# A one-layer language-model tower on one core: TensorE's softplus sum of the next head put first in its step

## The chip, the cores and the metric

The kernel runs on one core of one Trainium2 chip. The metric is the device time of one execution in microseconds, the median of three runs.

## The reference

For 8 sequences of 1024 tokens it looks up embeddings of width 512 (with trained additions to 64 rows), normalizes them, and applies a state-space layer and a sparse feed-forward layer. Cut to what matters here:

```python
ssm_params = x @ Wx                                   # B (128), C (128), delta_bias (32 heads)
gate = sigmoid(x @ Wg + bg)
delta = softplus(delta_bias[..., :, None] + B_ssm[..., None, :])   # 32 heads x 128 states
h[t] = exp(delta[t] * A) * h[t-1] + delta[t]**2       # scan over 1024 tokens
y = einsum('blhn,bln->blh', h, C_ssm)
out = ((y + x * Dp) * gate) @ Wo                      # then residual and layer norm
# feed-forward on the top 128 tokens of each sequence: gelu(fx @ W1 + b1) @ W2 + b2
```

All of it is fp32; the large products are split in high and low parts.

## The kernel before

Every engine runs its own hand-written program, and semaphores alone tie them together. `passes` calls each engine's `one(b, ...)` for b = -2 to 9; a pass is 32 steps, h = 0 to 31, one for each head. Pass b holds four jobs at once, switched by flags: `ssm` is the state-space scan of sequence b (b = 0 to 7), `pre` the embedding, projections and gate of sequence b + 1 (its 8 tiles start at steps 1, 4, 7, ... 22, `pre_step`), `post` the output projection of sequence b - 1 (tiles start at steps 6, 9, ... 27, `post_step`), `ffn` the router and feed-forward of sequence b - 2. Passes 2 to 6 have all four and are called full passes below; pass 0 has `pre` and `ssm`, pass 1 lacks `ffn`, pass 7 lacks `pre`.

One head goes through the engines like this. TensorE adds this head's delta bias to B in PSUM (`next_z`, L615 to L631): z of the 1024 tokens stands in the two banks of `ps_z`, the only copy, and the step to the next head is two matmuls (L629) that add the difference between the two heads' biases onto what is there. So the matmuls of head h + 1 wait until ScalarE has read head h (`s_zr`). ScalarE does four activations of 128x1024 for each head: exp of z (L495), the square for the head before (L449), ln (L504), exp of delta times A for the head before (L454). VectorE scans (L916) two steps later. Each four heads (a group) TensorE contracts the states with C in two halves (`contract`, L633 to L644, 16 fp32 matmuls each, two records each): half 0 at steps with h % 4 == 2, half 1 one step later. VectorE picks each half's result out of `ps_y` (L941, L946), and half 1 waits for the pick of half 0.

In a step TensorE's program goes, in order: contraction half 0 (h % 4 == 2); the transposes of a new `pre` tile into `ps_x` (L659, h = 1, 4, ... 22), which ScalarE rounds to `xt_hi` (L515) and VectorE completes to `xt_lo` (L960); the transposes of the tile's projection into `ps_p` (L667, L669, h = 4, 7, ... 25), which ScalarE evacuates (L537, L539); `next_z(h + 1)`; then `post`'s transposes (L683, read by `yt_hi`, L522), contraction half 1, the split products (L610, with the gate's bias at L701), and the feed-forward: broadcast of logits (L718), sums (L723, L728), first layer (L748, in chunks at steps 13, 15, 17, 19, read by `hid`, L551) and second layer (L755, steps 21 to 28). The Gelu (L587, with two table loads) follows the last `hid` in step 20 of ScalarE. At the end of a pass VectorE makes `db_parts` (L923, L924), for which the next pass's first z waits. `next_z(0)` stands before the loop.

ScalarE's order in a step is exp, square, ln, decay, then `xt_hi`, `yt_hi`, the copies of `pre`, the gate, `hid`, and the small layer-norm activations, of which L560 waits for VectorE's L990.

Of the kernel before, what the change touches and what calls it, by code (L numbers as in the profile page):

```python
# [13 lines left out]
H, N = 32, 128  # L14
# [50 lines left out]
def build(nc, ids, W, delta_t, train_row, train_col, Wx, Wg, bg, Wo, A_t, Dp, Wr, br, W1, b1_t, W2, b2, out):  # L65
# [7 lines left out]
    with ctx:  # L73
# [131 lines left out]
        def wait(eng, s, value):  # L205

            if value > 0:
                eng.wait_ge(s, value)
# [388 lines left out]
        def _(pe):  # L597
# [16 lines left out]
            def one(b, pre=False, ssm=False, before=False, post=False, ffn=False):  # L614
                def next_z(h):  # L615

                    if h == 0:
                        wait(pe, s_pe, TILES * (b + 1))
                        wait(pe, s_zr, H * b)
                        for half in range(2):  # L620
                            pe.matmul(ps_z[:, half, :], ident[:, :], br_raw[:, DM * half:DM * half + DM],
                                      start=True, stop=True,
                                      skip_group_check=True).then_inc(s_seed, 1)
                        wait(pe, s_dbl, b + 1)
                    else:
                        wait(pe, s_zr, H * b + h)
                    for half in range(2):
                        low = 2 * H * half
                        pe.matmul(ps_z[:, half, :], head_sel[low:low + 2 * H, h:h + 1].broadcast_to([2 * H, P]),  # L629
                                  db_parts[low:low + 2 * H, :], start=False, stop=True, tile_position=(low, 0),  # L630
                                  skip_group_check=True).then_inc(s_z, 1)  # L631
# [14 lines left out]
                if ssm:  # L646
                    next_z(0)
                for h in range(H):
                    g, left = h // GROUP - 1, h % GROUP
                    if left == 2 and (ssm if g >= 0 else before):  # L650
                        contract(b if g >= 0 else b - 1, g % GROUPS, 0)
# [9 lines left out]
                    if pre:  # L661
                        for t in range(TILES):
                            n = TILES * (b + 1) + t
                            if h == pre_step(t) + 3:
# [4 lines left out]
                                last = pe.matmul(ps_p[low:low + 2 * H, 2 * P:3 * P], proj[:, 2 * N:PROJ], ident[:, :],  # L669
                                                 start=True, stop=True, tile_position=(0, low))  # L670
                                last.then_inc(s_pb, 1)
                    if ssm and h + 1 < H:
                        next_z(h + 1)
                    if post:
                        for t in range(TILES):
                            n = TILES * (b - 1) + t
# [33 lines left out]
                    if ffn:  # L710
# [25 lines left out]
                        for c in range(CHUNKS):  # L736
                            if h == chunk_step(c):
# [18 lines left out]
                                last.then_inc(s_ff, 1)  # L756

            passes(pe, one)


# [340 lines left out]
```

## Time and profile before

| what | value |
|---|---|
| time, median of 3 runs (range) | 1754.23 us (1752.33 to 1756.89) |
| profiled execution, its own time | 1755.05 us |
| its span, first to last instruction | 1753.3 us |
| VectorE busy | 1408.8 us (80%) |
| ScalarE busy | 1351.5 us (77%) |
| TensorE matmuls busy | 1332.0 us (76%) |
| pass 5, 1010 to 1204 us (194 us): VectorE, ScalarE, TensorE | 172.64, 168.58, 161.77 us |

The passes with a scan start with their first z at 108.8 us (pass 0), about 261.7 (1), 425 (2), 620 (3), 813 (4), 1009 (5), 1204 (6), 1398 (7) and end at about 1567. All five full passes last 193 to 197 us and repeat the same order of waits. No engine is busy all the time: the question in each stretch is which engine runs without idle time there, and who waits for it.

### The profile page before, as it was taken

The numbers are of one execution on the slowest core, as the hardware profiler recorded it, in microseconds if no ns is written. First come the engines' busy times: TensorE is split into PE (matmuls) and PEld (weight loads), VectorE is DVE, ScalarE is ACT, GpSimd is POOL, SyncE is SP. The second block draws the span as 40 slices with busy tenths as digits, with TensorE's granted clock in tenths as the row PEclk, the third lists the DMA queues.
The fourth block names the chain that finished last, engine by engine and source line by source line (L and its number), as shares of the span: only waits on it lengthen the run. The fifth ranks groups of instructions, "written<-read, shape, count | busy, mean of one in ns | idle before, by whom it ended". The sixth has DMA issues, their size and how long they took to land.

```text
span 1753.3 us, 25574 instructions
## 1 busy us (share of the span) xinstructions
PE 1332.0 (76%) x9282; PEld 929.0 (53%) x9282; DVE 1408.8 (80%) x2027; ACT 1351.5 (77%) x1921; POOL 638.2 (36%) x427
## 2 busy tenths in 40 slices
PE   1868758885698858986798778996798748767836
PEld 1645535553576536853576446753576326535524
DVE  6437778998997889878997889878997988797440
ACT  0469999998789978998789878988799887971201
POOL 3433124553444352534353453444343222323300
PEclk9988868997899979997899979997899867877968
DMA  4322113333345442654254443654254413553725
GB/s 140 108 95 69 49 49 109 127 126 122 109 129 184 139 145 90 199 169 137 93 167 142 154 139 102 201 156 139 79 182 157 141 57 95 164 165 110 257 68 139
DMA packets 140673, 228.06 MB, mean 130 GB/s; under 512 B 18240, under 2 KB 51520, under 8 KB 140516
## 3 DMA queue, kind: packets, MB, share of 16 engines
q1 hardware_dynamic: 128436, 205.02, 35.8%
q0 software_dynamic: 12080, 21.15, 4.7%
q8 instruction: 74, 1.21, 0.3%
q14 instruction: 83, 0.68, 0.1%
HBM read 156.74 MB, written 86.11 MB: 139 GB/s over the span
## 4 chain that ended last, share of the span: by engine, by line
DVE 38%; PE 26%; ACT 22%; issue 11%; DMA 2%; SPq 1%; POOL 0%; DVEq 0%; ACTq 0%; POOLq 0%
DVE states L916 14%; ACT u L495 5%; ACT u L454 4%; PE ps_t L610 4%; PE ps_f L748 4%; PE ps_b L610 4%; ACT states L449 4%; DVE one_hot L878 3%; PE ps_p L610 3%; PE ps_z L629 2%; DVE one_hot L875 2%; DVE picked L941 2%; PE ps_y L640 2%; PE ps_f L755 2%; DVE y L946 2%
## 5 line engine op out<-in xcount | busy, mean ns | idle before, releaser
L916 DVE TENSOR_TENSOR_SCAN states<-u,states 128x1024 f32<-128x1024 f32 x256 | 625.0, 2442 | 28.8 <-ACT u L454 28.5
L629 PE MATMUL ps_z<-db_parts,head_sel 64*128 64x512 f32 x512 | 145.5, 565 | 203.0 <-ACT u L495 170.0
L454 ACT ACTIVATE u<-u,a_t 128x1024 f32<-128x1024 f32 x256 | 293.3, 1146 | 0.3
L495 ACT ACTIVATE u<-ps_z 128x1024 f32<-128x1024 f32 x256 | 260.3, 1017 | 41.5 <-PE ps_z L629 37.5
L504 ACT ACTIVATE u<-u 128x1024 f32<-128x1024 f32 x256 | 270.1, 1055 | 0.3
L449 ACT ACTIVATE states<-u 128x1024 f32<-128x1024 f32 x256 | 270.3, 1056 | 0.0
L409 POOL TENSOR_TENSOR q_xd<-q_xd,y 128x512 f32<-128x512 f32 x56 | 85.8, 1533 | 432.3 <-DMA q_xd<-skip 411.9
L629 PEld LDWEIGHTS ps_z<-db_parts,head_sel 64*128 64x128 f32 x512 | 53.5, 206 | 294.9 <-ACT u L495 215.6
L399 POOL TENSOR_TENSOR xn<-xn,dp_row 128x512 f32<-128x512 f32 x64 | 107.4, 1678 | 269.4 <-PE ps_x L659 269.1
L640 PE MATMUL ps_y<-states,b_and_c 128*32 128x128 f32 x4096 | 160.9, 305 | 43.7 <-DVE picked L941 30.1
L640 PEld LDWEIGHTS ps_y<-states,b_and_c 128*32 128x32 f32 x4096 | 120.3, 121 | 90.6 <-issue 65.4
L417 POOL TENSOR_TENSOR q_h<-q_h,x 128x512 f32<-128x512 f32 x60 | 98.6, 1645 | 129.7 <-DVE x L1020 129.6
L755 PE MATMUL ps_f<-ffn_w,hid 128*128 128x512 f32 x256 | 125.5, 621 | 7.5 <-ACT hid L587 6.3
L381 POOL DMA_INDIRECT emb<-adapted,row_i x64 | 90.8, 1419 | 102.7 <-DMA emb<-W,id_i 81.8
L748 PE MATMUL ps_f<-fxt,ffn_w 128*128 128x128 f32 x1024 | 123.6, 280 | 5.1 <-ACT hid L551 4.0
L748 PEld LDWEIGHTS ps_f<-fxt,ffn_w 128*128 128x128 f32 x1024 | 120.9, 196 | 8.9 <-issue 7.8
L960 DVE TENSOR_TENSOR xt_lo<-ps_x,xt_hi 128x512 fp32r<-128x512 f32 x64 | 44.1, 689 | 101.3 <-ACT xt_hi L515 101.1
L610 PE MATMUL ps_t<-wg_hi,xt_hi 128*128 128x512 f32 x256 | 119.8, 468 | 0.0
L610 PE MATMUL ps_b<-wo_hi,yt_hi 128*128 128x512 f32 x240 | 106.0, 441 | 10.6 <-DVE yt_lo L967 10.6
L610 PE MATMUL ps_t<-wg_hi,xt_lo 128*128 128x512 f32 x256 | 111.6, 436 | 0.0
L610 PE MATMUL ps_p<-wx_hi,xt_hi 128*128 128x320 f32 x256 | 96.1, 375 | 19.1 <-DVE xt_lo L960 19.0
L610 PE MATMUL ps_t<-wg_lo,xt_hi 128*128 128x512 f32 x256 | 110.3, 431 | 0.0
(186 smaller groups left out, 2848.5 us busy)
## 6 DMA issues: line engine op xcount, KB each, us to landing
ffn_w<-W SPq DMA_DIRECT2D x128, 512.0 KB, 4.7
embedded<-emb SPq DMA_DIRECT2D x64, 256.0 KB, 3.4
skip<-xn SPq DMA_DIRECT2D x64, 256.0 KB, 2.7
gates<-gate SPq DMA_DIRECT2D x64, 256.0 KB, 2.4
q_gate<-gates SPq DMA_DIRECT2D x64, 256.0 KB, 4.6
normed<-x SPq DMA_DIRECT2D x64, 256.0 KB, 4.5
q_h<-embedded SPq DMA_DIRECT2D x60, 256.0 KB, 2.8
out<-q_h SPq DMA_DIRECT2D x60, 256.0 KB, 2.6
```

The lines of the kernel that those rows point to most:

```text
L399: pool.tensor_tensor(xn[:, t % 2, :], xn[:, t % 2, :], dp_row[:, :], ALU.mult).then_inc(s_xd, 1)
L417: pool.tensor_tensor(h_rows(t, b), h_rows(t, b), x2[:, t % 2, :], ALU.add).then_inc(s_base, 1)
L449: act.activation(x[:, h // GROUP % 2, h % GROUP, :], u[:, i % RING, :], ACT.Square).then_inc(s_xa, 1)
L454: act.activation(u[:, i % RING, :], u[:, i % RING, :], ACT.Exp, scale=a_t[:, h:h + 1]).then_inc(s_a, 1)
L495: act.activation(now, z, ACT.Exp).then_inc(s_zr, 1)
L504: act.activation(now, now, ACT.Ln, bias=1.0).then_inc(s_d, 1)
L610: last = pe.matmul(psum, lhs[:, k, :], rhs[:, k, :], start=(k == 0 and j == 0), stop=(k == KC - 1 and j == 2 and not more))
L629: pe.matmul(ps_z[:, half, :], head_sel[low:low + 2 * H, h:h + 1].broadcast_to([2 * H, P]), db_parts[low:low + 2 * H, :], start=False, stop ...
L640: last = pe.matmul(ps_y[BLK * q:BLK * q + BLK, P * j:P * j + P], cs[c % 2][:, BLK * k:BLK * k + BLK], x[:, g % 2, :, BLK * k:BLK * k + BLK ...
L748: last = pe.matmul(ps_f[:, col:col + P], w[:, k, P * f:P * f + P], fxt[:, k, :], start=(k == 0), stop=(k == KC - 1))
L755: last = pe.matmul(ps_f[:, :], hid[:, f, :], w[:, j, :], start=(f == 0), stop=(f == FT - 1))
L916: dve.tensor_tensor_scan(s, u[:, i % RING, :], s, 0.0, ALU.mult, ALU.add).then_inc(s_scan, 1)
```

## The change

`next_z(h + 1)` moves from behind the projection's transposes to the top of TensorE's step. Nothing else changes: the same instructions, semaphores and counts, and no other engine's program is touched.

```diff
                 for h in range(H):
+                    if ssm and h + 1 < H:
+                        next_z(h + 1)
                     g, left = h // GROUP - 1, h % GROUP
                     if left == 2 and (ssm if g >= 0 else before):
                         contract(b if g >= 0 else b - 1, g % GROUPS, 0)
...
                                 last.then_inc(s_pb, 1)
-                    if ssm and h + 1 < H:
-                        next_z(h + 1)
                     if post:
```

## Rows read from the trace of the kernel before

**Rows 1.** The view of waits: engine, line, waited for: total, times, longest.
```profile
ACT rstd L560 <- DVE mv L990: 73.3, 19, 31.3
PE ps_z L629 <- ACT u L495: 170.0, 96, 6.4
ACT xt_hi L515 <- PE ps_x L659: 45.0, 24, 4.0
ACT u L495 <- PE ps_z L629: 37.5, 22, 4.7
```

**Rows 2.** Timeline, TensorE, pass 5, steps 13 to 16 (start, length, instruction, [idle]).
```profile
1086.68 0.60 PE L659 MATMUL ps_x<-ident,xn 128*128 128x128 f32 x4
...
1087.42 0.43 PE L669 MATMUL ps_p<-ident,proj 128*64 128x128 f32 x2
1088.68 0.50 PE L629 MATMUL ps_z<-db_parts,head_sel 64*128 64x512 f32 x2 [0.82 <-ACT u L495]
...
1108.18 0.60 PE L659 MATMUL ps_x<-ident,xn 128*128 128x128 f32 x4
```

**Rows 3.** Timeline, ScalarE, pass 5, step 16.
```profile
1108.81 0.60 ACT L515 ACTIVATE xt_hi<-ps_x 128x512 fp32r<-128x512 f32 x1 [0.92 <-PE ps_x L659]
```

**Rows 4.** Busy time by stretch: PE, PEld, DVE, ACT, POOL, clock, DMA, GB/s.
```profile
1088.60:1108.80 20.20, 20.12 (x181) 16.88 (x181) 18.33 (x21) 19.22 (x30) 9.21 (x7) 1.00 0.62 202
```

**Rows 5.** Timeline, TensorE, pass 5, step 19.
```profile
1125.32 0.50 PE L629 MATMUL ps_z<-db_parts,head_sel 64*128 64x512 f32 x2 [0.17 <-ACT u L495]
1125.75 1.08 PE L640 MATMUL ps_y<-states,b_and_c 128*32 128x128 f32 x32
...
1129.65 3.73 PE L748 MATMUL ps_f<-fxt,ffn_w 128*128 128x128 f32 x32
```

**Rows 6.** Timeline, ScalarE, pass 5, step 20.
```profile
1133.60 1.14 ACT L551 ACTIVATE hid<-ps_f,b1s 128x128 f32<-128x128 f32 x4
```

**Rows 7.** Timeline, TensorE, pass 5, steps 6 and 7.
```profile
1044.66 0.80 PE L629 MATMUL ps_z<-db_parts,head_sel 64*128 64x512 f32 x2 [2.94 <-ACT u L495]
1045.39 1.11 PE L683 MATMUL ps_b<-ident,q_gate 128*128 128x128 f32 x4
...
1051.66 0.66 PE L659 MATMUL ps_x<-ident,xn 128*128 128x128 f32 x4
```

**Rows 8.** Timeline, ScalarE, pass 5, steps 6 and 7.
```profile
1047.44 0.59 ACT L522 ACTIVATE yt_hi<-ps_b 128x512 fp32r<-128x512 f32 x1
...
1053.28 0.58 ACT L515 ACTIVATE xt_hi<-ps_x 128x512 fp32r<-128x512 f32 x1
```

**Rows 9.** Timeline, VectorE, pass 5, xt_lo of tile 2.
```profile
1053.89 0.69 DVE L960 TENSOR_TENSOR xt_lo<-ps_x,xt_hi 128x512 fp32r<-128x512 f32 x1
```

**Rows 10.** Busy time by stretch, columns as in rows 4, in passes 5 and 4.
```profile
1044.60:1050.80 6.20, 6.14 (x17) 4.73 (x18) 6.10 (x12) 6.17 (x10) 0.00 (x0) 0.50 0.07 25
...
849.60:852.80 3.20, 3.08 (x10) 2.35 (x11) 3.13 (x8) 3.20 (x5) 0.00 (x0) 0.50 0.01 0
```

**Rows 11.** Busy time by stretch, columns as in rows 4, in pass 5.
```profile
1054.00:1062.60 8.60, 5.71 (x41) 4.19 (x30) 8.20 (x19) 8.44 (x11) 2.36 (x2) 1.00 0.44 152
1169.20:1203.90 34.70, 23.56 (x188) 13.06 (x186) 34.17 (x43) 29.88 (x39) 17.73 (x10) 0.91 0.38 128
```

**Rows 12.** Timeline, TensorE, pass 5, step 10.
```profile
1071.27 1.93 PE L640 MATMUL ps_y<-states,b_and_c 128*32 128x128 f32 x32
```

**Rows 13.** Timeline, ScalarE, pass 5, step 10.
```profile
1074.28 0.60 ACT L515 ACTIVATE xt_hi<-ps_x 128x512 fp32r<-128x512 f32 x1 [3.10 <-PE ps_x L659]
```

**Rows 14.** Timeline, ScalarE, pass 5, step 27.
```profile
1175.11 1.02 ACT L495 ACTIVATE u<-ps_z 128x1024 f32<-128x1024 f32 x1 [0.94 <-PE ps_z L629]
```

**Rows 15.** Timeline, ScalarE, pass 7, step 11.
```profile
1458.15 1.02 ACT L495 ACTIVATE u<-ps_z 128x1024 f32<-128x1024 f32 x1 [4.68 <-PE ps_z L629]
```

**Rows 16.** Timeline, VectorE, pass 7, steps 11 and 12.
```profile
1457.42 0.69 DVE L941 TENSOR_TENSOR picked<-ps_y,diag 128x512 f32<-128x512 f32 x1 [0.23 <-PE ps_y L640]
...
1462.18 0.69 DVE L1011 TENSOR_TENSOR q_h<-q_h,ps_b 128x512 f32<-128x512 f32 x1 [1.15 <-PE ps_b L610]
```

## The prediction

> **What bounds the kernel now.** I read the busy shares first: VectorE 80%, ScalarE 77%, TensorE 76%, so none is the bound of the whole, and all full passes are alike. Then the view of waits. It has one row for the change and one against it. ScalarE's exp waits for z 37.5 us in all, in 22 places, while TensorE waits for exp before its z 170.0 us in 96 places, and `xt_hi` waits for the transposes 45.0 us in 24 places [rows 1]. So z is mostly early; what TensorE does ahead of z is, in part, done in time in which it waits anyway, and the transposes are what ScalarE more often waits for. Last the timelines of the three engines side by side, to see in each stretch who runs without idle time. In a full pass that changes hands: VectorE from about step 7 to 10; TensorE from z of head 14 to the transposes of step 16 (20.12 us busy of 20.20 [rows 4]); TensorE again in step 19 to the last chunk of the first layer; ScalarE over the Gelu; TensorE in steps 21 to 24; VectorE from step 25 to the end (34.17 of 34.70 us [rows 11]; the rest is gaps of under 0.1 us).
>
> **What the change does.** It adds and removes no instruction, moves no DMA and touches no queue but TensorE's; SP and GpSimd wait for other things. (SP loads weights when a chunk is used, so these loads shift with TensorE, and four slots cover them; no wait of L748 or L755 for weights is among the rows of waits.) It matters only in steps with something ahead of z: in a full pass 15 of 31 (h = 1, 2, 4, 6, 7, 10, 13, 14, 16, 18, 19, 22, 25, 26, 30), in pass 7 the eight contraction steps. The wait for exp now stands at the head of TensorE's queue, and behind it contraction half 0, the tile's transposes, and all later work of the step. Two prices follow. (a) Where TensorE came to z early, the work ahead of it filled the wait; now it comes behind the wait and pushes the rest of the step back by its whole length. (b) Where TensorE came late, the work behind z comes one z later: 0.43 us from the start of z to that of the next work [rows 5], 0.73 at the low clock [rows 7]; z comes earlier by the length of what it passes.
>
> **Steps 13 to 16, (a) and (b).** In step 13 the transposes run from 1086.68 to 1087.85, 1.17 us, and then TensorE idles 0.82 us until exp is done at 1088.6 [rows 2]. After the change z starts at the same time and the 1.17 us come behind it. From there TensorE has no idle time [rows 4] up to the transposes of step 16 at 1108.18 [rows 2], and `xt_hi` waits 0.92 us for just these [rows 3]. In step 16 z moves ahead of them too: +0.43. Together 1.17 + 0.43 = 1.6 us later, on ScalarE, which has no slack left there since it was waiting. Contraction half 0 of step 14 comes 1.6 us later too; its pick on VectorE then starts about 0.6 us later, which VectorE can afford, since it waits for `xt_hi` of step 16 afterwards. 5 full passes x 1.6 = **8.0 us**.
>
> **Step 19, (a).** TensorE idles 0.17 us before z [rows 5], with transposes like those of step 13 ahead of it. They come behind z: contraction half 1, output projection and the last chunk of the first layer follow without idle time. The chunk ended at 1129.65 + 3.73 = 1133.38 [rows 5], and `hid` started at 1133.60 behind ScalarE's decay [rows 6], 0.2 us after the chunk was ready. With the 1.17 us of the same transposes (step 13's [rows 2]) it starts 1.17 - 0.2 = 1.0 us later, and with it table loads, Gelu and exp of head 21, for which both other engines then wait. 5 x 1.0 = **5.0 us**.
>
> **Step 6, (a).** TensorE did contraction half 0 while exp of head 6 waited for the layer-norm statistics, idled 2.94 us more, and woke at the low clock: z 0.80, `post`'s transposes 1.11, granted clock 0.50 for the next 6.2 us in pass 5 (3.2 us in pass 4) [rows 7, 10]. Now the contraction stands between z and these transposes. At the low clock it takes 1.93 us [rows 12], 1.08 at the full one [rows 5]. The transposes ended at 1046.50 and would end 1.86 us (1.93 less the overlap) later, at 1048.36; `yt_hi` started at 1047.44 [rows 8]: +0.92. The tile's `xt_hi` at 1053.28 [rows 8] had its transposes at 1051.66 to 1052.32 [rows 7], which come 0.97 + 0.43 later (half of the 1.93 us, since the low stretch ends at its own time), at 1053.7: covered by the +0.92. VectorE takes `xt_lo` at 1053.89 [rows 9], with no idle time before it and next to none until it hands over the router's sums at 1062.6 (8.20 busy of 8.60 us, small gaps [rows 11]), so it passes the delay on to TensorE. Three full passes have the long low stretch, two the short one, where part of the transposes is fast again and I take 0.6: 3 x 0.92 + 2 x 0.6 = **4.0 us**. Bounds: 0 (VectorE has hidden slack) and 5 x 1.0.
>
> **Step 10, (b).** TensorE is late, `xt_hi` waits 3.10 us [rows 13] behind contraction and transposes at the low clock [rows 12]. z goes ahead at up to 0.73 us; 0.3 us of it is slack of VectorE's or is shared with the z that stood before the next copies. About 0.45 in four passes, nothing in pass 3, where ScalarE waits for VectorE right after: **1.8 us**, bounds 0 and 3.6.
>
> **Steps at nothing, with their cover.** Steps 1 and 2: TensorE waits 0.6 us longer and ScalarE's copies shift by it; ScalarE then idles in step 5 for the statistics (most of L560's 73.3 us [rows 1]). Step 4: the transposes wait for `xn` in either order. Step 7 is inside the sum of step 6. Step 18: the contraction 0.43 us later meets a pick that VectorE comes to just then. Step 22: `xt_hi` 0.43 later, but z of head 24 is TensorE's own work, on which exp waits. Steps 25 and 30: a busy ScalarE and VectorE. If one of these covers is gone, it costs 0.43 us x 5 = 2 us. Passes 0 and 1: ScalarE has hardly any idle time but at their start, and TensorE waits for it every few steps (most of the 96 waits [rows 1] are there, in pass 7 and before untouched steps): 0. Pass 8 and later have no z.
>
> **What is gained.** Step 26: z of head 27 passes the contraction, and exp, which waited 0.94 us [rows 14], starts up to 0.94 earlier. But VectorE is without idle time from step 25 until `db_parts`, on which the next pass starts [rows 11]: worth nothing, x 5; at most 4.7 us. Pass 7, step 10: exp idled 4.68 us for z [rows 15], which would come 1.9 us earlier. But the pick waited for the contraction, now 0.7 us later, and the next thing VectorE waits for is the output projection [rows 16], which TensorE reaches at the same time in either order: 0. Step 14 of pass 7 gains 0.3 us. Exp's waits at the start of passes are for `db_parts` and stay.
>
> **The sum.** 8.0 + 5.0 + 4.0 + 1.8 - 0.3 = 18.5 us against the profiled execution's own 1755.05: 1773.6. That execution is 0.8 us over the median of 1754.23, so the median becomes **1773 us**, 1.1% slower.
>
> **A rule that bears on step 6.** The idle time before z of head 7 grows from 2.94 to about 4 us, since the contraction no longer breaks it. The trace shows the clock granted at 0.50 after such a gap [rows 7, 10]. The Trainium skill (TensorE: Matmul & The Clock Gate, section on HAM oscillation) says the same of gaps in general, that work after a long one runs at half the clock, and would have the change lose more than the sum has. That is the third rival.
>
> **The rivals.**
> - *Only the TensorE-bound stretches pay.* VectorE has slack in steps 7 to 10 after all, so the 4.0 and 1.8 us are absorbed: 1754.2 + 8.0 + 5.0 - 0.3 = 1767. Speaks for it: the gaps in 8.20 of 8.60 us. Chance 0.15.
> - *Faster: z is what exp waits for.* If the tail of a pass is ScalarE's and not VectorE's, step 26 brings 0.94 x 5 = 4.7 us and pass 7 up to 1.9 + 0.3; if the delays of (a) are at the same time covered, 1754.2 - 6.9 = 1747. It decides at whether `db_parts` and `hid` come from VectorE and TensorE (the trace says so) or from ScalarE. Against it: 34.17 of 34.70 us [rows 11]. Chance 0.05.
> - *The clock.* In each full pass one more stretch like that of pass 4, 3.2 us at 0.50 [rows 10], falls where TensorE is the bound; each costs half of it: 5 x 1.6 = 8 us more, 1781. Against it: the stretch that costs most is at clock 1.00 and almost without a gap [rows 4]. Chance 0.10.
> - *Nothing.* The waits hide each other, or the new order does not reach the engine as written: 1754. Against it: TensorE's stretches without idle time in steps 13 to 16 and 19. Chance 0.10.
> - *The forecast:* 0.60, its own range 1768 to 1779.
>
> **Range and chances.** 1760 to 1783 takes in the forecast, the first rival and the clock, and leaves out nothing and faster. A measurement tells 0.3%, 5.3 us, from no change: under 1749 is faster (0.05), up to 1759.5 the same (0.11, the fourth rival and what little of the first falls short of it), the rest, 0.84, slower.
>
> **What would show it.** Right: TensorE's idle time before z in steps 13 and 19 stays as it was, with L667 and L669 behind z; `xt_hi` of step 16 waits about 2 us instead of 0.92; `hid` of step 20, which waited for nothing, waits about 1 us for L748; in step 6 `yt_hi` waits about 0.9 us for L683; full passes take 3.3 to 4 us more each, passes 0, 1 and 7 the same. Exp's 37.5 us of waits for z fall by some 7 us, to no use. Wrong: full passes of 193 to 197 us as before, or `xt_hi`'s 45.0 us unchanged.

## The result, and the profile after

| | before | after |
|---|---|---|
| median of the runs, made side by side | 1755.56 us | 1792.8 us |
| ratio of after to before | | 1.0206, 95% interval 1.0188 to 1.0225 |
| profiled execution's own time | 1755.05 us | 1792.25 us |
| its mean granted TensorE clock | 0.858 | 0.839 |

The change makes the kernel 2.1% slower; 1773 (1760 to 1783) had been forecast. The direction was right, the size was half of what came. In the code after the change the transposes stand two lines lower (L661, L669, L671 for L659, L667, L669).

First the head of the page of the kernel after and four rows of its view of waits, columns as in [rows 1]:

```profile
span 1790.5 us, 25574 instructions
PE 1351.0 (75%) x9282; PEld 943.5 (53%) x9282; DVE 1401.1 (78%) x2027; ACT 1354.7 (76%) x1921; POOL 610.7 (34%) x427
```

```profile
PE ps_z L629 <- ACT u L495: 211.0, 117, 6.4
ACT hid L551 <- PE ps_f L748: 58.3, 20, 6.7
ACT xt_hi L515 <- PE ps_x L661: 53.2, 25, 3.9
ACT u L495 <- PE ps_z L629: 31.1, 11, 4.3
```

TensorE does the same instructions and is busy 1351.0 us where it was 1332.0: 19 us of the same work at a lower clock. Its wait for exp ahead of z rose from 170.0 us in 96 places to 211.0 in 117 [rows 1]: what used to fill it now stands behind it. ScalarE's exp waits less for z, as forecast, 37.5 to 31.1 us, and it bought nothing.

**Where the 37 us are.** The starts of exp (L495) cut both traces at the same heads. In pass 5 of the kernel before, heads 13, 17 and 21 start at

```profile
1087.61 1.02 ACT L495 ACTIVATE u<-ps_z 128x1024 f32<-128x1024 f32 x1
...
1111.58 1.05 ACT L495 ACTIVATE u<-ps_z 128x1024 f32<-128x1024 f32 x1
...
1139.27 1.02 ACT L495 ACTIVATE u<-ps_z 128x1024 f32<-128x1024 f32 x1
```

and in pass 5 of the kernel after the same three at

```profile
1112.92 1.02 ACT L495 ACTIVATE u<-ps_z 128x1024 f32<-128x1024 f32 x1
...
1140.15 1.05 ACT L495 ACTIVATE u<-ps_z 128x1024 f32<-128x1024 f32 x1
...
1170.36 1.02 ACT L495 ACTIVATE u<-ps_z 128x1024 f32<-128x1024 f32 x1
```

From head 13 to 17 that is 23.97 before and 27.23 after, +3.26; from 17 to 21 it is 27.69 and 30.21, +2.52. The same subtraction for every full pass, summed over the five:

| from exp of head to exp of head | forecast | after minus before, us |
|---|---|---|
| 0 to 7 (step 6) | +4.0 | +4.3 |
| 7 to 13 (step 10) | +1.8 | +3.8 |
| 13 to 17 | +8.0 | +16.3 (3.23, 3.23, 3.31, 3.26, 3.30) |
| 17 to 21 | +5.0 | +12.6 (2.50 to 2.52 each) |
| 21 to 27 | gain of step 26, then lost | -7.7 |
| 27 to the next pass | takes it back | +3.6 |
| passes 0, 1, 7 and the ends | -0.3 | +4.3 |

The two stretches of steps 13 to 20 hold 28.9 of the 37.2 us and 15.9 of the 18.7 that the forecast is short by. The timeline of the kernel after, TensorE, pass 5, steps 13 and 19, shows what stands there now:

```profile
1113.99 0.57 PE L629 MATMUL ps_z<-db_parts,head_sel 64*128 64x512 f32 x2 [1.80 <-ACT u L495]
1114.49 1.11 PE L661 MATMUL ps_x<-ident,xn 128*128 128x128 f32 x4
1115.40 0.63 PE L669 MATMUL ps_p<-ident,proj 128*128 128x128 f32 x2
1115.96 0.69 PE L671 MATMUL ps_p<-ident,proj 128*64 128x128 f32 x2
1116.58 0.80 PE L610 MATMUL ps_b<-wo_hi,yt_hi 128*128 128x512 f32 x1
...
1153.87 0.50 PE L629 MATMUL ps_z<-db_parts,head_sel 64*128 64x512 f32 x2 [1.34 <-ACT u L495]
1154.31 0.66 PE L661 MATMUL ps_x<-ident,xn 128*128 128x128 f32 x4
1155.64 1.94 PE L640 MATMUL ps_y<-states,b_and_c 128*32 128x128 f32 x32
1157.51 0.80 PE L610 MATMUL ps_b<-wo_hi,yt_hi 128*128 128x512 f32 x1
```

The idle time ahead of z grew from 0.82 to 1.80 us in step 13 [rows 2] and from 0.17 to 1.34 in step 19 [rows 5]: the transposes of 1.17 us no longer fill it. Behind it the same instructions are slow: transposes 1.11 us where step 19 shows 0.66, contraction half 1 1.94 us for 1.08, the first matmul of the split product 0.80 for 0.50 in the kernel before. The busy time by stretch of the kernel after has the clock (columns as in [rows 4]):

```profile
1112.20:1113.90 1.70, 0.00 (x0) 0.00 (x0) 1.70 (x2) 1.67 (x5) 0.00 (x0) 1.00 0.14 49
1114.30:1117.70 3.40, 3.40 (x13) 2.35 (x12) 1.06 (x4) 3.40 (x7) 0.00 (x0) 0.50 0.93 234
1117.70:1136.70 19.00, 19.00 (x175) 15.75 (x173) 15.60 (x18) 15.58 (x24) 9.37 (x7) 1.00 0.52 179
1155.20:1158.60 3.40, 3.40 (x37) 2.41 (x38) 1.33 (x2) 3.36 (x7) 3.26 (x4) 0.51 0.00 0
```

1.70 us with no matmul; then 3.40 us, busy throughout, at half the clock (1.2 GHz); then 19 us at the full one without idle time. The stretch that was at 1.00 from z of step 13 on [rows 4] now begins with a slow piece. Step 19 has one too, which begins 1.4 us behind its z. All five full passes have both pieces, each of 3.4 us. Nothing behind them has room. On ScalarE, pass 5:

```profile
1071.87 0.60 ACT L522 ACTIVATE yt_hi<-ps_b 128x512 fp32r<-128x512 f32 x1 [0.86 <-PE ps_b L683]
...
1123.75 1.15 ACT L551 ACTIVATE hid<-ps_f,b1s 128x128 f32<-128x128 f32 x4 [1.65 <-PE ps_f L748]
...
1137.38 0.60 ACT L515 ACTIVATE xt_hi<-ps_x 128x512 fp32r<-128x512 f32 x1 [2.38 <-PE ps_x L661]
...
1164.68 1.14 ACT L551 ACTIVATE hid<-ps_f,b1s 128x128 f32<-128x128 f32 x4 [2.42 <-PE ps_f L748]
```

`yt_hi` of step 6 waits 0.86 us (0.92 forecast). The delay behind step 13 reaches ScalarE in two parts: `hid` of step 14, which had waited for nothing, waits 1.65 us, and `xt_hi` of step 16 2.38 instead of 0.92 [rows 3]. `hid` of step 20 [rows 6] waits 2.42 us where 1.0 was forecast.

### The profile page after: what moved, and what is told of

The parts are those of the page before. It is cut to its first block, busy times and chain, and to the rows that moved or that the text cites. A ratio compares the mean times of both kernels' runs of the same rounds, so it can differ in the third digit from the quotient of the medians.

```text
span 1790.5 us, 25574 instructions
## 1 busy us (share of the span) xinstructions
PE 1351.0 (75%) x9282; PEld 943.5 (53%) x9282; DVE 1401.1 (78%) x2027; ACT 1354.7 (76%) x1921; POOL 610.7 (34%) x427
## 4 chain that ended last, share of the span: by engine, by line
DVE 32%; PE 30%; ACT 24%; issue 12%; DMA 1%; SPq 1%; POOL 0%; DVEq 0%; POOLq 0%; ACTq 0%
DVE states L916 12%; ACT u L495 6%; PE ps_f L748 5%; PE ps_t L610 4%; ACT u L454 4%; ACT states L449 4%; PE ps_b L610 4%; PE ps_y L640 3%; PE ps_z L629 3%; DVE one_hot L878 3%; PE ps_p L610 3%; DVE one_hot L875 2%; PE ps_f L755 2%; DVE picked L941 2%; ACT u L504 2%
## 5 line engine op out<-in xcount | busy, mean ns | idle before, releaser
L629 PE MATMUL ps_z<-db_parts,head_sel 64*128 64x512 f32 x512 | 150.3, 568 | 245.3 <-ACT u L495 211.0
L495 ACT ACTIVATE u<-ps_z 128x1024 f32<-128x1024 f32 x256 | 260.4, 1017 | 35.0 <-PE ps_z L629 31.1
L399 POOL TENSOR_TENSOR xn<-xn,dp_row 128x512 f32<-128x512 f32 x64 | 98.4, 1537 | 289.4 <-PE ps_x L661 289.1
L640 PE MATMUL ps_y<-states,b_and_c 128*32 128x128 f32 x4096 | 173.0, 321 | 27.3 <-DVE picked L941 26.1
L640 PEld LDWEIGHTS ps_y<-states,b_and_c 128*32 128x32 f32 x4096 | 128.6, 127 | 64.5 <-issue 57.1
L381 POOL DMA_INDIRECT emb<-adapted,row_i x64 | 86.9, 1358 | 102.9 <-DMA emb<-W,id_i 81.8
L610 PE MATMUL ps_b<-wo_hi,yt_hi 128*128 128x512 f32 x240 | 109.9, 458 | 10.6 <-DVE yt_lo L967 10.6
L941 DVE TENSOR_TENSOR picked<-ps_y,diag 128x512 f32<-128x512 f32 x128 | 86.5, 676 | 36.3 <-PE ps_y L640 31.4
```

What stands on the lines that cost most here:

```text
L495: act.activation(now, z, ACT.Exp).then_inc(s_zr, 1)
L610: last = pe.matmul(psum, lhs[:, k, :], rhs[:, k, :], start=(k == 0 and j == 0), stop=(k == KC - 1 and j == 2 and not more))
L640: last = pe.matmul(ps_y[BLK * q:BLK * q + BLK, P * j:P * j + P], cs[c % 2][:, BLK * k:BLK * k + BLK], x[:, g % 2, :, BLK * k:BLK * k + BLK ...
L941: dve.tensor_tensor(picked[:, :].rearrange(v, c=BLK), ps_y[:, :].rearrange(v, c=BLK), diag32[:, :].unsqueeze(1).broadcast_to([P, DM // BLK ...
```

## The experiments

Each starts from the kernel before unless it says otherwise. "13 to 17" and "17 to 21" are the exp-to-exp differences against before, as in the table above, pass by pass.

**z first in steps 13 and 19 alone.**

```diff
                 for h in range(H):
+                    first = ssm and pre and ffn and h in (13, 19)
+                    if first:
+                        next_z(h + 1)
...
-                    if ssm and h + 1 < H:
+                    if ssm and h + 1 < H and not first:
                         next_z(h + 1)
```

> z first only in steps 13 and 19 of the five full passes, elsewhere as before. Theory (the clock): the transposes that filled TensorE's wait now stand behind it, the idle time of 0.8 and 0.2 us grows to 1.8 and 1.3 us, the granted clock falls to 0.50 behind it, and both together cost 3.2 us (steps 13 to 16, less 0.4 since z of step 16 stays behind its transposes) and 2.5 us in each full pass, some 26 us in five, of which the tail of the pass gives back up to 1.5 each: 1774 to 1782. Rival (displacement alone): 1.17 + 1.0 us in each of five passes, 1766, at a full clock in these stretches.

Measured: 1772.19 against 1754.44 us, 1.011 (1.0084 to 1.0135). That lies between what the two theories gave, since the clock fell in only three of the ten places. 13 to 17: 1.18, 2.67, 2.72, 2.70, 1.17. 17 to 21: 1.00 in all five. The busy time by stretch of this kernel behind z of step 13, passes 2 to 6 (in passes 2 and 6 from z on, in the others from where the clock falls, 0.6 to 0.8 us behind z):

```profile
506.22:509.62 3.40, 3.40 (x18) 2.50 (x19) 1.69 (x6) 3.40 (x5) 0.00 (x0) 1.00 0.90 278
703.70:707.10 3.40, 3.40 (x12) 2.36 (x11) 0.82 (x2) 3.40 (x8) 1.37 (x2) 0.51 0.53 184
901.70:905.10 3.40, 3.40 (x12) 2.45 (x12) 0.60 (x1) 3.40 (x7) 0.36 (x1) 0.50 0.88 302
1099.70:1103.10 3.40, 3.40 (x12) 2.45 (x12) 0.58 (x2) 3.40 (x7) 0.01 (x1) 0.50 0.94 296
1298.28:1301.70 3.42, 3.42 (x18) 2.52 (x19) 0.03 (x1) 3.42 (x5) 1.31 (x2) 1.00 0.61 183
```

This one trace holds both theories side by side. Where the clock stayed at 1.00 (passes 2 and 6) the cost is 1.17 and 1.18, the length of the two groups of transposes (1.17). Where it fell to 0.50 the cost is 1.5 more, and 18 matmul records fit into the stretch at the full clock, 12 at the low one. Step 19, never low here, costs the 1.0 us of the forecast, five times.

**The whole change, with the wait filled again.** All z first, and in steps 13 and 19 the same transposes are also done once more ahead of z. The real ones stay behind, so the displacement stays, and only TensorE's idle time shrinks.

```diff
+                    first = ssm and h + 1 < H
+                    if first and pre and ffn and h in (13, 19):
+                        for t in range(TILES):
+                            n = TILES * (b + 1) + t
+                            if h == pre_step(t):
...
+                                for k in range(KC):
+                                    pe.transpose(ps_x[:, P * k:P * k + P], xn[:, t % 2, P * k:P * k + P], ident[:, :])
+                            if h == pre_step(t) + 3:
...
+                    if first:
+                        next_z(h + 1)
```

> z first everywhere, as in the changed kernel, but in steps 13 and 19 of the full passes the same transposes are also done once more ahead of z (the later ones write the same values again), so that TensorE's wait is filled as before the change. The displacement stays, the long idle time goes. Theory (the clock): the granted clock stays at 1.00 behind these z, steps 13 to 16 cost 1.6 and step 19 about 1.0 us a pass, some 3.1 us a pass less than in the changed kernel: 1775 to 1780. Rival (the delay has another cause, such as VectorE's pick or hid's wait): 1790 to 1794 as with the change, since all of its work stands where it stood.

Measured: 1774.86 us, 1.011 (1.0084 to 1.0137), 17.9 us less than the kernel after with more work in it. 13 to 17: 1.73 to 1.75 in all five; 17 to 21: 0.96 to 0.97. From its timeline on TensorE, pass 5, step 13, and its busy time by stretch from there and from z of step 19:

```profile
1104.85 0.50 PE L629 MATMUL ps_z<-db_parts,head_sel 64*128 64x512 f32 x2 [0.67 <-ACT u L495]
1105.28 0.66 PE L677 MATMUL ps_x<-ident,xn 128*128 128x128 f32 x4
```

```profile
1104.85:1108.25 3.40, 3.40 (x18) 2.50 (x19) 1.70 (x6) 3.40 (x5) 0.00 (x0) 1.00 0.94 242
1143.20:1150.00 6.80, 6.78 (x67) 5.47 (x67) 3.97 (x5) 6.76 (x10) 5.25 (x4) 1.00 0.22 82
```

With 0.67 and 0.02 us of idle time in place of 1.80 and 1.34 the clock stays at 1.00 in all ten places, and the segments are those of the forecast (1.6 and 1.0). So the other 1.5 us of each place are the clock and not the order. The mean granted clock doesn't tell this: it is 0.843 here and 0.839 in the kernel after, since the low stretches of all other steps count in it too. Without the clock's part in these ten places the whole change takes 1774.9 us, within 2 us of the 1773 that had been forecast. That is luck in part: from head 21 to the next pass this kernel is 4.4 us shorter in all, and passes 0, 1, 7 and the ends are 4.1 us longer, where the forecast had 0 and -0.3.

**The whole change but for steps 13 and 19.**

```diff
+                    first = ssm and h + 1 < H and not (pre and ffn and h in (13, 19))
```

> z first in every step but 13 and 19 of the full passes. Theory: what is left is steps 6, 10, 16 and the start of passes 1 and 2: 1755 + 4 + 4 + 2 + 3 = 1768, 1762 to 1772; with the run that moves z in steps 13 and 19 alone its excess adds up to the whole 37 us, within some 5 us given back in the tails. Rival (the loss is spread over all steps): above 1775.

Measured: 1764.81 us, 1.0063 (1.0039 to 1.0087). 13 to 17 is +0.57 (the z of step 16, above all, comes ahead of its transposes), 17 to 21 is 0, and no place in steps 13 or 19 is at the low clock. The excess of 10.4 us and the 17.8 of the two steps alone make 28.2, not 37.2. The parts don't add up, since the number of places at the low clock differs: 10 of 10 in the whole change, 3 of 10 in the two steps alone. Seven places at 1.5 us are 10.5, about the 9 that are missing.

**z first in steps 6 and 10 alone, and in the steps that should gain.**

```diff
+                    first = ssm and pre and ffn and h in (6, 10)
```

> z first only in steps 6 and 10 of the five full passes. Theory of the prediction: in step 6 the contraction stands behind z at the low clock and yt_hi comes 0.9 us later (three passes) or 0.6 (two), in step 10 z delays the transposes by about 0.45 us: 5.8 us in all, 1758 to 1763. Rival (VectorE absorbs it): 1753 to 1757.

Measured: 1760.32 against 1755.53 us, 1.003 (1.0013 to 1.0046). Exp of head 0 to 7, pass by pass: 1.59, 0.98, 0.08, 0.98, 1.23, together 4.9 for the 4.0 of the forecast. The whole excess, 4.8 us, agrees with the 5.8 for both steps; the segment from head 7 to 13 (+1.3 here) differs by more than step 10's 1.8 us between traces of kernels that leave it alone, so that term can't be told on its own.

```diff
+                    first = ssm and h + 1 < H and (not pre or (ffn and h in (22, 26)))
```

> z first only in steps 22 and 26 of the full passes and in all steps of pass 7, the places where exp waits for z. Theory: exp of head 27 starts 0.9 us earlier, and the next pass starts no earlier, since VectorE makes db_parts; pass 7 changes by less than 1 us: 1752 to 1757, and the segment from step 24 to 27 is 0.9 us shorter, the one behind step 31 as much longer. Rival (exp's waits for z are on the path): 5 x 0.9 + 2 = 6.7 us faster, 1748.

Measured: 1753.19 us, 0.9991 (0.9971 to 1.001). Exp of head 27 comes 1.0 us earlier in all five full passes, and behind head 31 0.93, 1.75, 1.31 and 1.35 us are given back (in the last full pass -0.37). A gain in front of a VectorE without idle time [rows 11] is none.

**Is it the length of the idle time?** In the kernel before, z of step 13 is held up until ScalarE has finished the square that follows exp as well. No work is moved. (Below, this is "the late z".)

```diff
                     if ssm and h + 1 < H:
+                        if pre and ffn and h == 13:
+                            wait(pe, s_xa, H * b + h)
                         next_z(h + 1)
```

> The kernel before in its order, the transposes ahead of z, but in step 13 of the full passes z waits for ScalarE's next activation too (the square behind exp), some 0.95 us longer. The idle time before z grows from 0.8 to 1.8 us as in the changed kernel, and no work is moved. Theory (the length of the idle time brings the clock down): steps 13 to 17 cost 0.95 us where the granted clock stays 1.00 and 2.4 us where it falls to 0.50 for one stretch, which it does in most of the five passes: 1762 to 1768. Rival (the clock fell for what is issued, not for the idle time): 0.95 x 5 = 4.7 us, 1759, at clock 1.00.

Measured: 1761.39 us, 1.0032 (1.0014 to 1.0049). 13 to 17: 0.94 to 0.97 in all five, which is the late z itself. From its timeline on TensorE and its busy time by stretch, pass 5:

```profile
1094.47 0.50 PE L629 MATMUL ps_z<-db_parts,head_sel 64*128 64x512 f32 x2 [1.76 <-ACT states L449]
```

```profile
1092.70:1094.40 1.70, 0.00 (x1) 0.00 (x0) 1.67 (x3) 1.70 (x3) 0.00 (x0) 1.00 0.59 159
1094.50:1098.00 3.50, 3.50 (x16) 2.71 (x17) 1.83 (x5) 3.50 (x7) 1.50 (x2) 1.00 0.88 284
```

Idle for 1.76 us, nearly as long as in the kernel after, and the clock stays at 1.00, in this pass and in the other four (1.53 to 1.76 us). The theory that the length of this gap alone lowers the clock fell here: its 13 to 17 would have been some 2.4, and its time is just under what it gave. Two more kernels ask what else does. The first repeats the transposes behind the late z as well, so that TensorE has them on both sides of the gap:

```diff
+                    if ssm and pre and ffn and h == 13:
+                        for t in range(TILES):
...
+                                    pe.transpose(ps_x[:, P * k:P * k + P], xn[:, t % 2, P * k:P * k + P], ident[:, :])
...
+                        wait(pe, s_xa, H * b + h)
+                        next_z(h + 1)
```

> Step 13 of the full passes as in the run with the late z (transposes ahead, 1.8 us idle, z), and the same transposes once more behind z. Of the runs so far, transposes ahead with 0.65 us idle and again behind kept the clock at 1.00, transposes ahead with 1.8 us idle and none behind kept it too, and none ahead, 1.8 us idle, transposes behind lost it in all five passes. If idle time and transposes behind it together bring the clock down: 0.50 for a stretch, steps 13 to 17 longer by 0.95 + 1.17 + 1.5 = 3.6 us. If what is missing is the work ahead of the idle time: clock 1.00, 2.1 us.

Measured: 1769.85 against 1753.64 us, 1.0087 (1.0059 to 1.0115). 13 to 17: 2.11, 2.11, 2.14, 3.64, 2.13. Four passes cost 0.94 + 1.17 = 2.11 and keep the clock; the one with the longest gap (1.61 us; the others 1.38) is at 0.50 and costs 1.5 more. The second has z first in steps 13 and 19 and moves the transposes behind the output projection too, so that dense products follow the gap at once:

```diff
-                    if pre:
+                    if pre and not (ffn and h in (13, 19)):
...
+                    if pre and ffn and h in (13, 19):
+                        for t in range(TILES):
...
+                                    last = pe.transpose(ps_x[:, P * k:P * k + P], xn[:, t % 2, P * k:P * k + P], ident[:, :])
+                                last.then_inc(s_pt, 1)
...
```

> In steps 13 and 19 of the full passes the transposes stand behind z and behind the dense split product of the output projection: the idle time before z is as long as in the changed kernel (1.8 and 1.3 us), but full-width matmuls come behind it. If the sparse transposes behind the idle time bring the clock down: clock 1.00 in both. If the idle time does: 0.50 as with the change. The time itself is not the question, since xt_hi of step 13 comes 1.9 us later: 1762 to 1785.

Measured: 1779.76 us, 1.0146 (1.0117 to 1.0176). Step 13 is at the low clock in passes 2, 3 and 5, step 19 in none (17 to 21 is +2.3 there at full clock, since the transposes come later still). Dense products right behind z don't keep the clock up in step 13, so the transposes there are not needed to bring it down.

**The kernel after, and the two steps alone, once more.** No edit. The question is whether a kernel has its low places always in the same passes.

> The changed kernel once more. If the fall of the clock belongs to its order and not to the moment: again at 0.50 behind z in steps 13 and 19 of all five full passes, segments 3.2 and 2.5 us longer, about 1790. If it is a matter of the moment: in some passes only, and 1775 to 1790.

Measured: 1791.29 us in one execution. Step 13 is low in five of five passes (in two of them for 6.8 us, and there 13 to 17 is 4.73 and 4.79, that is 1.74 + 2 x 1.5), step 19 in three of five where the first trace had five.

> z first only in steps 13 and 19, once more; the first time the clock fell behind z of step 13 in three passes of five and in step 19 in none, with the same idle times (1.6 and 1.3 us) as in the changed kernel. If the moment decides: another pattern. If the order decides: the same three passes. 1768 to 1780.

Measured: 1778.28 us in one execution. The busy time by stretch behind z of step 13, passes 2 to 6, of this second execution:

```profile
506.40:509.70 3.30, 3.30 (x12) 2.19 (x11) 0.60 (x4) 3.30 (x6) 0.00 (x0) 0.50 0.89 296
704.40:707.70 3.30, 3.30 (x12) 2.12 (x13) 1.60 (x6) 3.30 (x5) 0.00 (x1) 0.50 0.94 323
905.70:909.00 3.30, 3.30 (x11) 2.26 (x10) 0.78 (x2) 3.30 (x8) 0.43 (x1) 0.50 0.83 276
1104.34:1107.74 3.40, 3.40 (x18) 2.50 (x19) 0.01 (x2) 3.40 (x5) 1.13 (x2) 1.00 0.56 174
1301.70:1305.00 3.30, 3.30 (x12) 2.11 (x13) 0.65 (x4) 3.30 (x5) 0.00 (x0) 0.50 0.92 277
```

Passes 2, 3, 4 and 6 are low, where the first execution of the same program had 3, 4 and 5; step 19 is low in passes 3 and 6, where it had none, and costs 2.55 and 2.57 there. The instructions are the same, and the idle time ahead of z in step 13 is 1.60 or 1.84 us in both, so it isn't the order alone that decides which place is hit. What else does was not found.

**The opposite edit.** If filling a wait is worth more than an early z, the longest wait inside a full pass should be filled. In the kernel before, TensorE idles 4.59 us in step 21 while ScalarE loads tables and does the Gelu. Here its transposes for the output projection and the gate's split product, both ready, go ahead of that z.

```diff
-                    if ssm and h + 1 < H:
+                    late = ssm and pre and ffn and h in (21,)
+                    if ssm and h + 1 < H and not late:
                         next_z(h + 1)
...
+                    if late:
...
+                                wait(pe, s_ge, n)
+                                split_product(ps_t[:, :], xt_hi, xt_lo, wg_hi, wg_lo, more=True)
+                                pe.matmul(ps_t[:, :], ones_r[:, :], bias_g[:, :], start=False, stop=True).then_inc(s_pg, 1)
+                        next_z(h + 1)
...
-                            if h == pre_step(t) + 2:
+                            if h == pre_step(t) + 2 and not late:
```

> The kernel before, but in step 21 of the full passes the transposes of post and the gate product go ahead of z, into the 4.6 us in which TensorE waits for exp behind the Gelu. If idle time ahead of a z is what matters (for the work that it holds back and for the clock behind it), TensorE's stretch of steps 21 to 24 ends up to 4 us earlier, and ScalarE's waits there (yt_hi 1.7, xt_hi 1.4, exp 0.5 us) go: 2 to 3.6 us a pass, 1737 to 1745. Rival (the pass ends with VectorE, which has no idle time after step 25, and takes little of it over): 1750 to 1755.

Measured: **1742.84 us against 1754.44, 0.9939 (0.9917 to 0.9962)**, faster than both kernels. z of step 21 on TensorE and the stretch behind it, pass 5, first in the kernel before (timeline, then busy time by stretch):

```profile
1140.35 0.79 PE L629 MATMUL ps_z<-db_parts,head_sel 64*128 64x512 f32 x2 [4.59 <-ACT u L495]
```

```profile
1140.35:1147.15 6.80, 6.80 (x19) 4.95 (x19) 3.41 (x2) 6.74 (x11) 2.15 (x2) 0.56 0.52 157
```

and then in this kernel:

```profile
1132.20 0.49 PE L629 MATMUL ps_z<-db_parts,head_sel 64*128 64x512 f32 x2 [0.90 <-ACT u L495]
```

```profile
1132.20:1139.00 6.80, 5.13 (x49) 2.81 (x50) 3.40 (x3) 6.74 (x11) 1.86 (x1) 1.00 0.84 271
```

The gate product ran in the gap, the gap is 0.90 us, and the 6.8 us behind it are at clock 1.00 with idle time to spare instead of 0.56 with none. Exp of head 21 to 27 is 2.0 to 4.5 us shorter in each full pass. How much of that is the work moved and how much the clock was not separated.

> As the run that fills step 21 (post's transposes and the gate product ahead of z), and the same in step 6, where TensorE waits 2.9 us for exp. Theory: step 21 brings its 12 us again; in step 6 TensorE is not the bound (VectorE is until step 10), so at most the transposes for yt_hi and the clock gain, 0 to 0.5 us a pass: 1739 to 1744. If z of head 7 comes too late behind 3.7 us of work (it has 4.0 us), it costs instead. Rival (every filled wait pays its length): 5 x 2.9 us more, 1730.

The same in steps 6 and 21 (`h in (6, 21)`): 1741.89 us, 0.993 (0.9908 to 0.9952). Step 6 adds nothing that can be told from none, although its gap is longer than those of steps 13 and 19: behind it VectorE sets the pace [rows 11].

## Why the prediction was wrong

**Which step failed.** The sum took the work behind z in steps 13 and 19 at full clock, and it turned the clock down with the sentence that "the stretch that costs most is at clock 1.00 and almost without a gap". That was a reading of the kernel before. The change makes a gap at the head of just this stretch, and the prediction had the number in hand: 0.82 us of idle time plus the 1.17 that no longer fill it, 0.17 plus 1.17 in step 19. It asked the question of the longer gap for step 6 only. What the runs show in its place is one term more, 1.5 us for each stretch of 3.4 us at 0.50, ten times: 15 of the 18.7 us that were missing.

**The clock as a rival** had the mechanism and almost the price (1.6 us a stretch, half of 3.2), with a chance of 0.10 and one stretch in each full pass. There were two, in all five passes, and both at the front of stretches without slack. The Trainium skill (TensorE: Matmul & The Clock Gate, section on HAM oscillation), named for step 6, tells of waits for DMA of about 3 to 5 us, behind which the work runs at half the clock. The gaps here are shorter: behind 1.80 and 1.34 us in the kernel after the clock is 0.50 all the same, behind the 1.76 us of the late z it is 1.00.

**Steps 13 to 16, displacement: right.** Forecast 1.17 + 0.43 = 1.6. Measured at full clock: 1.17 for step 13 alone (two passes of the first experiment), 0.57 for the rest (five passes of the third), 1.74 together (five passes of the second). The way was not quite as told: `hid` of step 14 waits too, and not only `xt_hi` of step 16.

**Step 19, displacement: right.** Forecast 1.0, measured 0.96 to 1.00 in ten passes at full clock.

**Step 6: right as far as it can be told**, 3.9 to 5.1 us in the five traces that have z first there, for 4.0; in kernels that leave the segment alone it moves by -1.4 to +2.4. `yt_hi` waits 0.86 us for 0.92. That VectorE hands the delay on was read from its busy time; the 4.8 us by which the run with steps 6 and 10 alone is longer agree with it.

**Step 10: open.** The segment moves by +1.3 to +4.3 us in the five traces that have z first in step 10, and by -1.6 to +6.0 in kernels that leave it alone, so neither the 1.8 us nor nothing can be ruled out.

**Gains at nothing: right.** Exp of head 27 came 0.86 us earlier in each full pass (0.94 forecast at most), 4.3 us in all, and 3.6 of them were lost again by the next pass. Not foreseen are the other 3.4 us of the -7.7, from head 21 to 24. They are not a gain of the order: the kernel with only steps 13 and 19 changed has them too (4 of its 5 passes are 1.2 to 1.4 us shorter there). In those passes the low stretch at z of step 21 ends sooner behind this z: 6.0 to 6.3 us in the kernel before, 4.3 to 4.5 in the kernel after, 3.2 to 3.7 in the one with the two steps. That a stretch can return earlier to the full clock when the work ahead of it has shifted was in no rival.

**Passes 0, 1 and 7** were to stay the same; pass 1 is 2.9 us longer, 2.9 to 3.3 in the four traces that have z first there. In the kernels that leave pass 1 alone it is 0.2 to 1.8 us longer too, so some 2 us are the order's. Its low stretches in steps 13 to 23 (13.6 us, none before) don't explain them: some of the kernels that leave it alone have up to 10.3 us of these. Pass 0 is 1.0 to 1.9 us longer in the same four traces and -0.1 to 0.2 in the others. So the change costs some 3 us in these two passes, where the prediction had 0.

**The other rivals.** "Only the TensorE-bound stretches pay" (1767), "faster" (1747) and "nothing" (1754) are out by the time; against the first, steps 6 and 10 alone cost 4.8 us besides.

**What stays open** is why a gap lowers the clock or doesn't. Over all runs: up to 0.82 us of idle time, all with the transposes ahead, none of the places in steps 13 and 19; 1.33 us in step 19, 10 of 25; 1.60 to 1.84 us in step 13 with nothing but its own products ahead, 20 of 25; 1.38 to 1.76 us with the transposes ahead, 1 of 10. The counts speak for what lies ahead of the gap, but don't show it: four of these ten gaps are 1.38 us, shorter than the others of step 13. The same program falls in different passes from one execution to the next, so the length of the gap and the order are not the whole condition.

## What to carry to other kernels

An engine that takes its instructions in order should have work that is ready ahead of a wait, not behind it: in this kernel, moving the wait to the front added up to the length of all it passed where the engine was early and had no slack behind, and the earlier z paid back next to nothing, since VectorE set the end of the pass. On TensorE the same edit widens idle gaps, so redo the sum at the low clock for every stretch without slack that starts behind a gap that the edit has grown, even where the trace of before shows 1.00. Look for a long gap with TensorE's work setting the pace behind it, and fill it: in step 21 that gave 0.6%, where the early z cost 2.1%; in step 6, with VectorE setting the pace, it gave nothing that could be told.

## What the runs showed that was not expected

- Gaps of 1.3 to 1.8 us can bring TensorE to the low clock; the prediction had looked at it only behind 2.94 us. In steps 13 and 19 a low stretch lasts 3.4 us (6.8 in two of them) and costs 1.5 us for each 3.4.
- It can begin late: in pass 5 of the kernel after 0.3 us behind z in step 13 and 1.4 us behind it in step 19, in the middle of products without a gap.
- The same program hits other passes in its next execution (step 13 in 3, 4, 5 and then in 2, 3, 4, 6). The times were 1770.98 us with three low places and 1778.28 with six; three places at 1.5 us are 4.5 of the 7.3 between them.
- Doing the transposes of steps 13 and 19 twice in each full pass, the first time in the gap, took 17.9 us less than leaving the gap empty.
